# Gate product moved into the attention, statistics into the degree stage, packed column starts, casts on ScalarE

**Profile.** The page is one execution under the profiler, slowest core; times in us unless marked ns, Lnnn a source line. Parts: engine busy times, 40 slices in busy tenths (PEclk is TensorE's granted clock), DMA queues, the critical chain, the costliest instruction groups (busy, mean ns, idle before and its releaser), DMA issues. The chain is left out here.

```text
span 1370.4 us, 33357 instructions
## 1 busy us (share of the span) xinstructions
PE 1040.4 (76%) x9008; PEld 720.6 (53%) x9008; DVE 1124.0 (82%) x5345; ACT 834.2 (61%) x2576; POOL 894.3 (65%) x914
## 2 busy tenths in 40 slices
PE   1227577575777989899858989888988898889853
PEld 0101001010036988797736767677766776768642
DVE  8979799797975767665538897999899989897967
ACT  5367577575732000012328797989888979797933
POOL 5757777576677776657027777777777777777610
PEclk9855555555556999999857796989798979795955
DMA  8000000000010000003365555555555555554301
GB/s 310 0 18 22 18 22 18 14 21 17 19 27 19 19 19 21 18 15 89 99 200 142 142 150 135 152 145 149 142 146 144 148 140 151 139 152 134 102 1 23
DMA packets 102737, 117.92 MB, mean 86 GB/s; under 512 B 28289, under 2 KB 86556, under 8 KB 102428
## 3 DMA queue, kind: packets, MB, share of 16 engines
q0 software_dynamic: 35584, 56.95, 16.1%
q1 hardware_dynamic: 65180, 50.51, 13.3%
q10 hardware_dynamic: 1792, 8.36, 1.5%
HBM read 91.69 MB, written 24.04 MB: 84 GB/s over the span
## 5 line engine op out<-in xcount | busy, mean ns | idle before, releaser
L1021 POOL DMA_INDIRECT row_ring<-target_rows,rec_ring x464 | 443.1, 955 | 199.6 <-issue 124.1
L437 POOL DMA_INDIRECT edge_records<-record_ring,row_i x416 | 403.5, 970 | 188.1 <-issue 122.6
L354 PE MATMUL ps_counts<-dst_hot,src_hot 128*128 128x500 bf16 x416 | 205.0, 597 | 139.4 <-issue 97.0
L354 PEld LDWEIGHTS ps_counts<-dst_hot,src_hot 128*128 128x128 bf16 x416 | 28.6, 105 | 315.3 <-ACT src_hot L491 188.3
L1089 ACT ACTIVATE turn<-ps_turn 128x512 bf16<-128x512 bf16 x232 | 138.0, 595 | 71.7 <-PE ps_turn L1036 69.2
L744 DVE TENSOR_SCALAR dst_hot<-iota_cols,column_in_window 128x500 bf16<-128x500 f16 x416 | 149.5, 400 | 34.3 <-issue 34.3
L1070 PE MATMUL ps_sum<-row_ring,edge_weight 128*128 128x65 f32 x928 | 175.7, 320 | 1.7 <-DVE sum_slots L1171 1.4
L1097 ACT ACTIVATE by_src<-neg,score 128x128 f32<-128x128 bf16 x464 | 159.9, 393 | 24.6 <-DVE hidden_relu L1162 21.4
L1045 PE MATMUL ps_hid<-parts_of_pair,turn 128*128 128x145 bf16 x1392 | 171.0, 255 | 0.8 <-DVE hidden_sum L1145 0.8
L1083 ACT ACTIVATE edge_weight<-by_src,shift 128x128 f32<-128x128 f32 x464 | 157.7, 387 | 3.3 <-DVE shift L1178 3.3
L1145 DVE TENSOR_TENSOR hidden_sum<-ps_hid,row_ring 128x290 f32<-128x290 f32 x232 | 105.3, 454 | 56.6 <-PE ps_hid L1047 37.8
(11 more groups left out here) (248 smaller groups left out, 2217.8 us busy)
## 6 DMA issues: line engine op xcount, KB each, us to landing
parts_of_pair<-source_rows SPq DMA_DIRECT2D x232, 108.8 KB
edge_records<-pad_records ACTq DMA_DIRECT2D x8, 986.0 KB, 12.7
rec_ring<-edge_records SPq DMA_DIRECT2D x58, 136.0 KB
row_ring<-target_rows,rec_ring POOLq DMA_INDIRECT x464
edge_records<-record_ring,row_i POOLq DMA_INDIRECT x416, 2.2
attr_ring<-in_attr SPq DMA_DIRECT2D x26, 112.0 KB
source_rows<-adjacency SPq DMA_DIRECT2D x25, 108.8 KB, 2.2
target_rows<-adjacency SPq DMA_DIRECT2D x25, 104.5 KB, 2.1
```

The source lines that it names most:

```text
L354: last = nc.tensor.matmul(ps_c[s][:], src_hot[:, s, j, :], dst_hot[:, s, j, :], start=(j == 0), stop=(j == 1))
L437: pool.indirect_dma_start(table[:, :], bass.IndirectOffsetOnAxis(ap=row_i[:, t:t + 1], axis=0), ring[:, j % SLOTS, k, :], None).then_inc(s ...
L1021: pool.indirect_dma_start(rows[:, t, :], None, qtable[:, :], bass.IndirectOffsetOnAxis(ap=rec[:, t, 0:1].bitcast(I32), axis=0)).then_inc(g ...
```

**Timings so far.**

| what | us |
|---|---|
| median of 3 runs (lowest, highest) | 1370.34 (1366.08, 1372.56) |
| the profiled execution's own time | 1372.21 |
| its span in the profile | 1370.4 |

**Computes.**

```python
h = relu(layernorm(x))
x = x + gcn3(h, edges)            # 3 layers: h @ W, scaled by degree^-1/2 on both sides, summed over edges, + b
h = relu(layernorm(x))
feat   = concat([h[src], edge_attr_16, h[dst]], axis=1)
scores = relu(feat @ W_att1.T + b_att1) @ W_att2.T + b_att2
alpha  = segment_softmax(scores, src)
msg    = segment_sum(alpha * (h @ W_lin.T + b_lin)[dst], src)
gi     = h @ W_ih.T + b_ih        # "the nodes' gates", 3*64 columns
gh     = msg @ W_hh.T + b_hh
x = x + gru(gi, gh, msg)
```

**Modification.** The `gate_rows` table in memory is gone: the gates' product (a transpose, a multiply, two ScalarE copies for each node tile) is made in the attention, for 13 tiles before its first pair and for 12 in its last steps, two a step. `LAG` is 8 in place of 10. The first normalisation's statistics go from GpSimd, ahead of the first batch, to VectorE behind the counting loop. Two column starts share one 32-bit word, so that a load of 52 registers serves 104 pairs, and each use masks or shifts its register. For the 13 batches prepared in the counting loop, three of six operations (two casts of the attributes, one of the rest) go to ScalarE. The first record load of the attention is issued ahead of the wait for the bins.

```diff
@@ front
-    LAG = 10
+    LAG = 8
-                sp.dma_start(gtable[:, i, :], gates_of(i)).then_inc(stored, 16)
@@ gpsimd
-            pool.wait_ge(loaded_x, 32)
-            halves(x_sb[:], mean3)
-            ...
-            nc.gpsimd.tensor_scalar(var, var, 1.0 / D, EPS, ALU.mult, ALU.add).then_inc(var_ready, 1)
@@ scalar, counting loop
+                j = shared_at(i, 0)
+                if j is not None:
+                    act.wait_ge(attr_sem[j % ASLOTS], attr_landed(j))
+                    if j >= SLOTS:
+                        act.wait_ge(scattered[j % SLOTS], 16 * BATCH * (j // SLOTS))
+                    nc.scalar.activation(parts_in_ring(j)[:, :, 0, :], attr_in[:, j % ASLOTS, :, :], ACT.Copy)
+                    nc.scalar.activation(parts_in_ring(j)[:, :, 3, :], attr_in[:, j % ASLOTS, :, :], ACT.Copy).then_inc(first_part, 1)
+                j = shared_at(i, 3)
+                if j is not None:
+                    act.wait_ge(rest_ready, j - EARLY + 1)
+                    nc.scalar.activation(parts_in_ring(j)[:, :, 1, :], rest[:], ACT.Copy).then_inc(second_part, 1)
@@ scalar and tensor, tables
-                nc.scalar.activation(gates_of(i), ps_g[:], ACT.Copy).then_inc(kept_a, 1)
-                if i >= 1:
-                    pe.wait_ge(kept_a, i)
-                nc.tensor.matmul(ps_g[:], h_t[w][0:D + 1, :], w_node[:, G1:Q1], start=True, stop=True).then_inc(made, 1)
@@ vector, counting loop
-            ch.link(nc.vector.tensor_copy(win_i[:], w_all[0:1, :]))
+            ch.link(nc.vector.scalar_tensor_tensor(win_i[:].unsqueeze(2), two[:, :, 1:2], float(1 << WBITS), two[:, :, 0:1], ALU.mult, ALU.add))
+            def window_of(n):
+                two = at[n // 2 % LOADED]
+                one = two >> WBITS if n % 2 else two & ((1 << WBITS) - 1)
+                return nc.s_assert_within(one, 0, N - 1, ...)
-                if i >= 2 and (i - 2) % LOADED == 0:
-                    at = load(win_i, i - 2)
+                if i >= 2 and (i - 2) % (2 * LOADED) == 0:
+                    at = load(win_i, (i - 2) // 2)
-                    win = columns[:, :, bass.ds(at[(i - 2) % LOADED], W)]
+                    win = columns[:, :, bass.ds(window_of(i - 2), W)]
-                if i >= 10 and (i - 10) % 16 == 0:
-                    prepare()
+                j = shared_at(i, 2)
+                if j is not None:
+                    next(batches)
+                    v.wait_ge(first_part, j - EARLY + 1)
+                    nc.vector.tensor_copy(ring[:, j % SLOTS, :, 0:2].bitcast(I32), hdr[:, j * BATCH:(j + 1) * BATCH, :].bitcast(I32))
+                    nc.vector.tensor_tensor(rest[:], attr_in[:, j % ASLOTS, :, :], parts_in_ring(j)[:, :, 0, :], ALU.subtract).then_inc(rest_ready, 1)
+                j = shared_at(i, 5)
+                if j is not None:
+                    v.wait_ge(second_part, j - EARLY + 1)
+                    nc.vector.tensor_tensor(parts_in_ring(j)[:, :, 2, :], rest[:], parts_in_ring(j)[:, :, 1, :], ALU.subtract).then_inc(prepared, 1)
@@ vector, behind the loop
+            v.wait_ge(loaded_x, 32)
+            ch.link(nc.vector.tensor_reduce(mean, x_sb[:], AX.X, ALU.add))
+            ch.link(nc.vector.tensor_scalar(mean, mean, 1.0 / D, None, ALU.mult))
+            ch.link(nc.vector.tensor_tensor(h[:], x_sb[:], bcast(mean, NB), ALU.subtract))
+            ch.link(nc.vector.tensor_tensor(h[:], h[:], h[:], ALU.mult))
+            ch.link(nc.vector.tensor_reduce(var, h[:], AX.X, ALU.add))
+            nc.vector.tensor_scalar(var, var, 1.0 / D, EPS, ALU.mult, ALU.add).then_inc(var_ready, 1)
+            prepare()
+            prepare()
@@ edge_attention, sync
-            sp.dma_start(gi[:], gtable).then_inc(gates_in, 16)
-            sp.wait_ge(ready, 1)
                 sp.dma_start(rec[:, 2 * u:2 * (u + GR), :], tview[:, 2 * i:2 * (i + GR), :]).then_inc(rec_in[u // GR], 16)
+                if i == 0:
+                    sp.wait_ge(ready, 1)
@@ edge_attention, tensor (scalar has the two copies at the same places)
+    def gates_turn(pe, k):
+        done(pe, h_copied, k - 2)
+        nc.tensor.transpose(ps_ht[k % 2], h[:, k, :], keep["ident"][:]).then_inc(h_turned, 1)
+    def gates_multiply(pe, k):
+        done(pe, h_copied, k)
+        done(pe, gates_kept, k - 2)
+        nc.tensor.matmul(ps_gates[k % 2], h_t[:, k % HT, :], w_node[:, G1:Q1], start=True, stop=True).then_inc(gates_made, 1)
+            for k in range(BEFORE + 1):
+                if k < BEFORE:
+                    gates_turn(pe, k)
+                if k >= 1:
+                    gates_multiply(pe, k - 1)
+            done(pe, gates_kept, BEFORE - 1)
             pe.wait_ge(ready, 1)
-            for i in range(NG + 9):
+            for i in range(NG + 10):
+                for k in late(i):
+                    gates_turn(pe, k)
+                for k in late(i - 1):
+                    gates_multiply(pe, k)
```

More of the change, by code:

```diff
@@ L47 @@
 SPLIT3 = (0, 1, 2)
+G1, Q1, ONE, L1 = HW, HW + 3 * D, 2 * H1 + 1 + 3 * D, 2 * HW + 3 * D
 BATCH = 16
@@ L52 @@
 LOADED = 52
+WBITS = 12
+assert N < 1 << WBITS and NP % (2 * LOADED) == 0
 BYTES = {F32: 4, I32: 4, BF16: 2, F16: 2}
@@ L134, in gnn_kernel @@
     ptable = nc.dram_tensor("source_rows", [NB, P, 3 * HW], BF16, kind="Internal").ap()
-    gtable = nc.dram_tensor("gate_rows", [P, NB, 3 * D], F32, kind="Internal").ap()
     words = (nc.sbuf_usable_end - nc.sbuf_base) // 4 - 64
@@ L165, in gnn_kernel @@
             h = front(nc, ctx, keep, edges, weights, mem.rest(), adj_at, adj_end, adj, x, src, dst, attr, w_gcn, b_gcn, eye, upper,
-                      table, qtable, ptable, gtable, w_att1t, b_att1, w_att2, b_att2, w_lint, b_lin, w_iht, b_ih, w_hht, b_hh, part_mask)
+                      table, qtable, ptable, w_att1t, b_att1, w_att2, b_att2, w_lint, b_lin, w_iht, b_ih, w_hht, b_hh, part_mask)
         nodes = Mem(nc, adj_at, adj_end)
@@ L169, in gnn_kernel @@
         with ExitStack() as ctx:
-            edge_attention(nc, ctx, nodes.rest(), Mem(nc, adj_end, edges_end), keep, weights["w_edge"], weights["w2"], acc, gi,
-                           table, qtable, ptable, gtable)
+            edge_attention(nc, ctx, nodes.rest(), Mem(nc, adj_end, edges_end), keep, weights["w_edge"], weights["w2"], weights["w_node"],
+                           h, acc, gi, table, qtable, ptable)
         with ExitStack() as ctx:
@@ L194, in front @@
 def front(nc, ctx, keep, edges, weights, mem, adj_at, adj_end, adj, x, src, dst, attr, w_gcn, b_gcn, eye, upper, table, qtable,
-          ptable, gtable, w_att1t, b_att1, w_att2, b_att2, w_lint, b_lin, w_iht, b_ih, w_hht, b_hh, part_mask):
+          ptable, w_att1t, b_att1, w_att2, b_att2, w_lint, b_lin, w_iht, b_ih, w_hht, b_hh, part_mask):
     def sem(name):
@@ L235, in front @@
     endp = keep["endp"]
-    ln_tmp = ring[:].rearrange("p s t c -> p (s t c)")[:, 0:NB * D].rearrange("p (b d) -> p b d", d=D)
-    assert SLOTS * BATCH * REC >= NB * D
     (padded, loaded_ids, loaded_rows, loaded_x, loaded_const, pool_made, prefilled, counted_bins, prefixed, picked, summing,
@@ L243, in front @@
                          "var_ready", "std_ready", "adj_diagonal"))
-    prepared, split = (sem(n) for n in ("batch_prepared", "attr_split"))
+    prepared, split, first_part, rest_ready, second_part = (
+        sem(n) for n in ("batch_prepared", "attr_split", "attr_first_part", "attr_rest_ready", "attr_second_part"))
     scattered = [sem(f"scattered{k}") for k in range(SLOTS)]
@@ L252, in front @@
     bin_t = count_mem("src_bin_turned", [P, 2, NP], I32)
-    win_i = count_mem("window_at", [1, NP], I32)
+    win_i = count_mem("windows_at", [1, NP // 2], I32)
     w_all = count_mem("windows_wide", [P, NP])
@@ L285, in front @@
     w_node, w_edge, w2, w_hh, we, mask = (weights[k] for k in ("w_node", "w_edge", "w2", "w_hh", "we", "mask"))
-    A1, G1 = 0, HW
-    Q1, ONE, L1 = HW + 3 * D, 2 * H1 + 1 + 3 * D, 2 * HW + 3 * D
+    A1 = 0
     we_r, we_p = p_rest[:, 0, :], tmp2[:].rearrange("p s d -> p (s d)").bitcast(BF16)[:, 0:3 * HW].rearrange("p (k c) -> p k c", k=3)
-    assert AC % 2 == 0 and 3 * HW + 1 + 2 * QL + 6 * D <= (LAG + 1) * BN
+    assert AC % 2 == 0 and 3 * HW + 1 + 2 * QL <= (LAG + 1) * BN
     def parts_of(i):
@@ L296, in target_of @@
         return words[:, a:a + QL]
-    def gates_of(i):
-        a = (i * AC + 3 * HW + 1) // 2 + QL
-        return words[:, a:a + 3 * D]
     normed, var2, std2, h_turned, h_turned_c, made, kept_a, kept_p, stored = (
@@ L329, in front @@
     ps_agg = [bank(f"ps_agg{k}", 3 * D) for k in range(2)]
-    ps_t, ps_o, ps_ht, ps_g = bank("ps_aggt", P), bank("ps_out", D), bank("ps_node_turned", P), bank("ps_gates_in", 3 * D)
+    ps_t, ps_o, ps_ht = bank("ps_aggt", P), bank("ps_out", D), bank("ps_node_turned", P)
     ps_aq = [bank(f"ps_node{k}", HW + QL) for k in range(2)]
@@ L348, in front, with shared_at, parts_in_ring @@
     assert E // PAIR == NP - 1
+    EARLY, FIRST = 2, 10
```

(104 more changed lines are left out.)

**Forecast.** Four stages in series, with VectorE limiting the counting loop and GpSimd's gathers pacing the attention: -17 - 14 + 6 - 12 - 7 - 6 + 5 = -45 us, so 1326 us, 1308 to 1346 in 8 of 10 cases.

**Effect.** The edit saved 3.5% of the run time.

The changed kernel takes 1322.47 us (median of 4 runs, 1320.88 to 1323.11) where the kernel before took 1369.11 us beside it: a ratio of 0.9653, with a 95% interval of 0.9639 to 0.9668. It is 46.6 us faster, and takes 3.5 us less than the 1326 us that were forecast. The profiled execution's span is 1319.9 us, against 1370.4 us before.

What follows compares the result with a forecast made beforehand.

Steps and rivals of the forecast that it cites:

- Fills of registers: Counting loop, VectorE: half as many register fills, out of 34.3 us of issue, take away 17 us.
- unpacking: Counting loop: masking or shifting a register 208 times, together with the new hand-offs, gives back an estimated 6 us.
- Casts on ScalarE: Counting loop: three casts a batch leave VectorE over 13 batches, 14 us off; ScalarE, 204 of 315 us busy, has room.
- Statistics: Degrees stage, behind the counting loop: the statistics fit into VectorE's idle 15 of 21 us and cost nothing.
- Third layer and tables: Third layer: 15 steps without the gates' product save 12 us; remaining tables: an estimated 7 of 29 us go.
- a little waiting for the second normalisation: Remaining tables: a little waiting for the later normalisation, already taken off within the 7 us gain; no separate size.
- The attention's start and drain: Attention: first gather some 6 us sooner without the gates' load; 12 late products in the drain give 5 us back.
- the loop: Counting loop, limited by VectorE: fills take away 17 us and casts 14 us; unpacking and hand-offs give back 6 us.

**Why the prediction was right in time, with some of its steps wrong.**

**The main cause.** The time fell by 46.6 us because four pieces that follow each other became shorter, three of them as meant: the counting loop by 19.0 us, the layers with the tables by 17.5, the wait for the attention's first gather by 7.8, and, not meant, the ranking by 10.7. Undoing one part of the change at a time cost, by the medians: the gates' product back in the third layer, with the distance of 10 tiles and the gates' load, 17.1 us; one column start a register 14.5 us; the casts on VectorE 5.3 us; the statistics on GpSimd 4.5 us. Each of these is uncertain by 3 to 4 us. They sum to 41.4 of the 46.6 us (45 us by the ratios to the kernel before, each taken on the same chip); what is left was not taken apart.

**Fills of registers: right.** The forecast was 17 us for two fills fewer. The issue time of the loop fell from 34.3 to 17.4 us, and with one start a register again the kernel took 1337.01 us, 14.5 more. That unpacking would cost something was wrong: the addition that uses the unpacked start takes 665 ns, and 664 ns without unpacking.

**Casts on ScalarE: the step that failed.** The forecast took 14 us off for three casts in each of 13 batches, with the argument that ScalarE was busy for only 204 of 315 us and so had room; 6 us were set against it for unpacking and hand-offs together. VectorE did lose the casts, but it gained 13.0 us of waits for TensorE's counts, about 1 us a batch. ScalarE takes its work in the order of its program. It ran ahead to the cast of the rest and stood there for VectorE, 82.9 us in 13 waits, with the one-hot that TensorE needed next behind that cast. Two runs show it. With all casts back on VectorE the kernel lost only 5.3 us (1327.81 us). With the second cast merely two pairs later, and the same work, the waits for the counts vanished and the kernel took 1306.39 us, 16.1 less. From there to all casts on VectorE it is 21.4 us, so the casts were worth more than the 14 us forecast once the hand-off came late enough; why more was not tried. The share of busy time was the wrong thing to read: it says that an engine has room, not that it has it at the place in its order where the work is put.

**Statistics: the other step that failed.** The forecast said that they "fit into its idle 15 of the 21 us of the degrees and cost nothing". That is so for their new place: VectorE reads the degrees 18.6 us after the loop's last addition, 19.5 before, and still waits 4.5 us for TensorE there (12.9 before). It overlooked what they cost in the old place. GpSimd's additions ran beside VectorE's ranking, and the ranking is on the path: the first one-hot of the loop came at 83.0 us before and 72.3 us after, with the 23 offset instructions at 18.4 and 13.0 us. With the statistics put back alone it came at 82.5 us. The kernel as a whole was only 4.5 us longer (1327.01 us with them put back), as later stages were shorter in that run; why they were was not tried. The Trainium skill ("SBUF — State Buffer", section "Who interferes with whom") says that a VectorE instruction with two SBUF inputs contends with a GpSimd instruction that reads SBUF. The trace agrees with the kinds of instruction: the offsets with two tensors as inputs, 18.4 and 13.0 us, and the product of ranks, 6.4 and 5.6 us, are among those that grew.

**Third layer and tables: right in sum, each part off.** Forecast were 12 us in the third layer and 7 us in the remaining tables. From the layer's first aggregation to the start of its last one it took 78.2 us in place of 86.5; from there to the attention's first load 26.1 us in place of 35.5. Most steps with tables repeat every 3.36 us in place of 4.34. The forecast had named a little waiting for the second normalisation as the price of the shorter distance. TensorE now waits for VectorE's split of the tables six times, 4.4 us in all (once, 1.6 us, before), four of them with the split right behind VectorE's instructions of that normalisation; whether the shorter distance or the shorter step brings these waits was not tried apart.

**The attention's start and drain: right in kind.** The first gather comes 7.8 us sooner relative to the stage's first load (forecast 6). The forecast gave the gates' load as the reason; 3.0 us come from issuing the record load first, and 4.8 us from its shorter way, now that neither the gates' load nor the loads of the pairs' source parts are under way beside it; which of the two mattered was not tried. From the last gather to the last sum, the drain, the late products cost 2.4 us (forecast 5); over all kernels run, the drain took 20.6 to 23.9 us with late products and 18.4 and 18.5 without. With the gates put back in the third layer the first gather came 9.9 us after the first load again, and the kernel took 1339.61 us.

**The pace of the gathers: unforeseen.** 464 gathers took 587.2 us after and 583.2 us before, at a median of 953 ns in place of 946. That these 4 us reach the end is not shown. With the statistics put back the gathers took 583.6 us again, but from the first gather to the last sum it was 607.5 us, against 608.0 in the changed kernel. The drain was longer there, 23.9 us in place of 20.8, with TensorE busy for 23.7 of them; its granted clock was 0.50, the lower level of 1.2 GHz, against a mean of 0.61 in the changed kernel's drain.

That the forecast total of 45 us was near the measured 46.6 is in part luck, as two misses offset each other: the loop gave 19.0 us where 25 were expected, and the ranking gave 10.7 us where nothing was.

**What to carry to other kernels.**

Before work goes to an engine with idle time, find where in that engine's order it will stand, and what lies behind it: a hand-off there and back needs so many steps of distance that what lies behind it still comes in time, here five pairs in place of three, for 16 us; other distances were not tried. When work leaves GpSimd, read not only whether it was on the path itself but which VectorE instructions ran beside it, and compare their lengths with the same instructions elsewhere. And price bulk fills of registers: two fills of 52 registers were 14.5 us of a serial loop, while taking two values out of one register cost nothing that could be seen.

**What the runs showed of the hardware that was not expected.**

- VectorE's instructions grew by very different amounts beside GpSimd's additions: a product of 128x10400 from 5.6 to 6.4 us, two scalings of 128x416 from 0.9 to 3.4 us, a cast of 128x25 from 0.18 to 1.66 us. GpSimd suffered as well: in the run with the statistics put back its first addition of 128x800 took 18.77 us while VectorE's scan of 21.82 us and that cast ran, and a later one of the same size 2.10 us.
- The time that GpSimd takes for an indirect DMA depends on the kernel in a small and steady way. In the two kernels with the statistics on GpSimd (before, and the run that put them back) the gathers' median is 946 ns and the scatters' 958 ns; in the other five it is 953 and 967 ns. First the kernel before, then the changed one, then the run with the statistics put back (ns minimum/median/maximum, first and last start in us):

```profile
L1021 POOL DMA_INDIRECT row_ring<-target_rows,rec_ring x464: 942/946/1095, 710.5 to 1293.7; - x155
```

```profile
L1071 POOL DMA_INDIRECT row_ring<-target_rows,rec_ring x464: 949/953/1098, 654.6 to 1241.8; - x155
```

```profile
L1083 POOL DMA_INDIRECT row_ring<-target_rows,rec_ring x464: 942/946/1101, 661.5 to 1245.1; - x155
```

  The 3.6 us on 464 gathers go with the statistics and not with the gates, as the run with the gates put back has 953 ns too. Why was not tried.
- A fill of 52 registers stops VectorE for about 8.5 us, 0.16 us a register, in each kernel.
